# Masking the causal diagonal on GpSimd, after the exponential, instead of with products on TensorE before it

### Which function is being tuned?

```python
def attention(x, wq, wk, wv, wo):          # 32 heads, 8 key/value heads, head size 128
    q, k, v = x @ wq.T, x @ wk.T, x @ wv.T  # split into heads, rotary embedding on q and k
    ...
    scores = jnp.einsum('bhqd,bhkd->bhqk', q, k) / math.sqrt(HD)
    causal = jnp.tril(jnp.ones((S, S), dtype=bool))
    scores = jnp.where(causal, scores, jnp.finfo(scores.dtype).min)
    probs = jax.nn.softmax(scores, axis=-1)
    out = jnp.einsum('bhqk,bhkd->bhqd', probs, v)
    ...
    return out @ wo.T

x = _layernorm(x + attention(x, ...))       # x: (8, 2048, 4096) float32
row_scale = jnp.clip(jnp.mean(jnp.abs(weight), axis=1), 1e-08, None)
y = jnp.einsum('bsi,oi->bso', x, jnp.sign(weight / row_scale[:, None]))
out = _layernorm(x + y * row_scale * scale_param)
```

### Which lines change?

TensorE no longer adds the mask: a diagonal block is its one score product. ScalarE takes the exponential as before. A new step "select", right behind each diagonal "score" in the list, has GpSimd run one affine_select in place on the 128x128 diagonal squares of both blocks of the pair (128 partitions x 2 x 128 bf16) that writes 0 where the key comes later than the query, and raises a semaphore g_sel. The products with the values on TensorE and the additions on VectorE wait for g_sel on a diagonal pair, and for ScalarE on the others as before. GpSimd also goes on with what it had: it issues the loads of the weights, and multiplies the output of each group with the reciprocals (L977). The mask's load and its tensor are gone.

```diff
@@ -31,6 +31,12 @@
     h, i = divmod(p, 20)
     qc = max(q for q in range(4) if PAIRS0[q] <= i)
     return h, qc, 2 * (i - PAIRS0[qc])
+
+
+def select_no(p):
+
+    h, qc, j0 = pair_of(p)
+    return 2 * (h * 4 + qc) + (j0 - 4 * qc) // 2 if j0 >= 4 * qc else None
 
 
 def last_pair(gi):
@@ -103,6 +109,8 @@
         for i in range(n):
             for p in pairs[max(i - i0, 0) * len(pairs) // (n - i0):max(i + 1 - i0, 0) * len(pairs) // (n - i0)]:
                 steps.append(("score", p))
+                if pair_of(p)[2] >= 4 * pair_of(p)[1]:
+                    steps.append(("select", p))
                 if p:
                     steps.append(("acc", p - 1))
                 if len(scored) == 2:
@@ -193,7 +201,6 @@
     i_sp = dt("sp", [128, IC], F32, kind="ExternalInput").ap()
     i_cos = dt("ropecos", [128, S], F32, kind="ExternalInput").ap()
     i_sin2 = dt("ropesin2", [128, S], F32, kind="ExternalInput").ap()
-    i_tri2 = dt("trimask2", [128, 128], F32, kind="ExternalInput").ap()
     i_eye = dt("eye128", [128, 128], F32, kind="ExternalInput").ap()
     o_out = dt("out", [IC, 128, S], F32, kind="ExternalOutput").ap()
     d_at = dt("attn_scr", [NH, 128, S], BF16, kind="Internal").ap()
@@ -220,7 +227,7 @@
     l_ah, l_xn, l_xast = sems("l_ah", 10), sems("l_xn", 3), sems("l_xast", 3)
     l_xl, l_nst = sems("l_xl", 3), sems("l_nst", 3)
 
-    v_one, t_proj, v_mul, v_rope, a_vt = sem("v_one"), sem("t_proj"), sem("v_mul"), sem("v_rope"), sem("a_vt")
+    g_sel, v_one, t_proj, v_mul, v_rope, a_vt = sem("g_sel"), sem("v_one"), sem("t_proj"), sem("v_mul"), sem("v_rope"), sem("a_vt")
     t_ring, a_ring, a_rcp = sem("t_ring"), sem("a_ring"), sem("a_rcp")
     t_pv, a_pv = sem("t_pv"), sem("a_pv")
     v_sum, v_acc, v_accb, g_att = sem("v_sum"), sem("v_acc"), sem("v_accb"), sem("g_att")
@@ -241,7 +248,6 @@
     EYEB = en(nc.sbuf_tensor("eyeb", [128, 128], BF16))
     ONE128 = en(nc.sbuf_tensor("one128", [128, 128], BF16))
     ONE32 = en(nc.sbuf_tensor("one32", [128, 128], F32))
-    TRIMB = en(nc.sbuf_tensor("trimb", [128, 128], BF16))
     CSC = en(nc.sbuf_tensor("csc", [128, IC], F32))
     SPC = en(nc.sbuf_tensor("spc", [128, IC], F32))
 
@@ -345,9 +351,16 @@
     def item_stored(eng, n):
         eng.wait_ge(l_nst[n % 3], 16 * (n // 3 + 1))
 
+    def exponentials_ready(eng, p):
+
+        if select_no(p) is None:
+            eng.wait_ge(a_ring, RING["score", p] + 1)
+        else:
+            eng.wait_ge(g_sel, select_no(p) + 1)
+
     def tensor_program(t):
         t.wait_ge(v_one, 2)
-        t.wait_ge(l_const, 32)
+        t.wait_ge(l_const, 16)
 
         def start(p, c0, c1):
 
@@ -397,18 +410,14 @@
             for j in (j0, j0 + 1):
                 c0 = max(0, j - 4 * qc) * 128
                 po = (j % 2) * 512
-                diag = j >= 4 * qc
                 mm = t.matmul(ring_bank(e)[:, po + c0:po + 512], kt[:, j * 128:(j + 1) * 128],
-                              QT[gi % N_QT][:, c0:512], start=True, stop=not diag)
-                if diag:
-                    mm = t.matmul(ring_bank(e)[:, po + c0:po + c0 + 128], TRIMB[:], EYEB[:],
-                                  start=False, stop=True)
+                              QT[gi % N_QT][:, c0:512], start=True, stop=True)
             mm.then_inc(t_ring, 1)
 
         def product(p):
             h, qc, j0 = pair_of(p)
             gi, vb = h * 4 + qc, VB[(h // GQ) % 2]
-            t.wait_ge(a_ring, RING["score", p] + 1)
+            exponentials_ready(t, p)
             if j0 == 0:
 
                 t.wait_ge(a_ring, RING["turn", (h // GQ) * 2 + qc // 2] + 1)
@@ -549,7 +558,7 @@
             h, qc, j0 = pair_of(p)
             gi, pb = h * 4 + qc, PB[p % 3]
             c0, c1 = max(0, j0 - 4 * qc) * 128, max(0, j0 + 1 - 4 * qc) * 128
-            v.wait_ge(a_ring, RING["score", p] + 1)
+            exponentials_ready(v, p)
             if n_sum:
                 v.wait_ge(v_sum, n_sum)
             if gi >= 1 and j0 == 0:
@@ -935,7 +944,6 @@
 
     def gpsimd_program(g):
         g.dma_start(out=EYEB[:], in_=i_eye).then_inc(l_const, 16)
-        g.dma_start(out=TRIMB[:], in_=i_tri2).then_inc(l_const, 16)
         def weights_strip(n):
 
             src, i = {"q": i_wq, "k": i_wk, "v": i_wv}[STRIPS[n][0]], STRIPS[n][1]
@@ -976,6 +984,15 @@
                     g.wait_ge(l_att[gi % 2], 16 * (gi // 2))
             g.tensor_tensor(dst, PVS[gi % 2][:], RDB[gi % 2][:], op=ALU.mult).then_inc(g_att, 1)
 
+        def select(p):
+
+            h, qc, j0 = pair_of(p)
+            c0 = (j0 - 4 * qc) * 128
+            blocks = PB[p % 3][:, c0:c0 + 768].rearrange("p (b s) -> p b s", b=6)[:, 0:6:5, :]
+            g.wait_ge(a_ring, RING["score", p] + 1)
+            g.affine_select(blocks, blocks, pattern=[[0, 2], [1, 128]], compare_op=ALU.is_ge, fill=0.0,
+                            base=0, channel_multiplier=-1).then_inc(g_sel, 1)
+
 
         g.wait_ge(t_proj, 12)
         weights(0, 0)
@@ -989,6 +1006,8 @@
                 if TILES[x[1]][0] == "q":
                     w = TILES[x[1]][1]
                     g.dma_start(out=d_wo[w], in_=i_wo[w]).then_inc(l_wo, 16)
+            elif x[0] == "select":
+                select(x[1])
             elif x[0] == "norm":
                 normalize(x[1])
             elif x[0] == "sign" and x[1:] != (31, 1):
@@ -1052,15 +1071,12 @@
     sin2 = sinT.copy()
     sin2[0:64, :] *= -1.0
     sin2 = np.ascontiguousarray(sin2)
-    tri = np.where(np.arange(128)[:, None] <= np.arange(128)[None, :],
-                   0.0, -1.0e30).astype(np.float32)
-    tri2 = np.ascontiguousarray(tri.T)
     eye = np.eye(128, dtype=np.float32)
     shared = {
         "wq_s": _strips(L0_attn_wq), "wk_s": _strips(L0_attn_wk), "wv_s": _strips(L0_attn_wv),
         "wo_s": _strips(L0_attn_wo), "wf_s": _strips(L0_ffn_weight),
         "sp": np.ascontiguousarray(L0_ffn_scale_param.reshape(IC, 128).T),
-        "ropecos": cosT, "ropesin2": sin2, "trimask2": tri2, "eye128": eye,
+        "ropecos": cosT, "ropesin2": sin2, "eye128": eye,
     }
     per_core = []
     for b in range(8):
```

### What did one profiled run look like?

One profiled execution on the slowest core, in us unless ns is written; L12 is line 12 of the kernel. 1 busy time (PEld: TensorE's weight loads), 2 busy tenths in 40 slices (PEclk: granted clock), 3 DMA queues, 4 the chain that ended last, 5 costly groups with the idle time before them and its releaser, 6 DMA issues.

```text
span 3875.7 us, 60462 instructions; the slowest of 8 cores (3857.2 to 3875.7 us)
## 1 busy us (share of the span) xinstructions
PE 3706.8 (96%) x18852; PEld 1814.0 (47%) x18852; DVE 2433.3 (63%) x3600; ACT 1196.8 (31%) x1859; POOL 541.6 (14%) x815
## 2 busy tenths in 40 slices
PE   4889999999999999999998999999999999999896
PEld 1344444444444444444443444444444444444785
DVE  0377887878878788686772333344445566577876
ACT  0044555545455544545550000111111111100110
POOL 5011111111111111111110000111111111111120
PEclk8899999999999999999999999999999999999998
DMA  9744544545444534434365444589975667588875
GB/s 149 116 87 78 100 77 82 91 83 96 79 84 86 90 74 88 77 68 90 57 198 166 153 152 152 168 235 240 236 227 163 198 198 201 158 252 260 257 233 168
DMA packets 198776, 558.74 MB, mean 144 GB/s; under 512 B 25280, under 2 KB 52416, under 8 KB 183232
## 3 DMA queue, kind: packets, MB, share of 16 engines
q0 software_dynamic: 66096, 251.77, 30.8%
q1 hardware_dynamic: 132368, 303.11, 27.8%
HBM read 538.59 MB, written 184.03 MB: 186 GB/s over the span
## 4 chain that ended last, share of the span: by engine, by line
PE 81%; DMA 7%; DVE 5%; issue 3%; ACT 1%; SPq 1%; another core or an unknown queue 1%; POOL 0%; DVEq 0%; ACTq 0%; POOLq 0%
PE pj L374 31%; PE sr L475 24%; PE pj L475 12%; PE sr L401 6%; PE pv L422 5%; DMA out<-ny 3%; DMA xl<-yf_scr 1%; DMA xtb<-xt 1%; PE sr L363 1%; DVE tf L614 1%; SPq L841 1%; PE pj L363 1%; DVE yfb L628 1%; DVE yfb L685 1%; PE sr L431 1%
## 5 line engine op out<-in xcount | busy, mean ns | idle before, releaser
L374 PE MATMUL pj<-xtb,ws 128*128 128x512 bf16 x5760 | 1347.6, 380 | 3.4 <-DVE qt L542 3.2
L374 PEld LDWEIGHTS pj<-xtb,ws 128*128 128x128 bf16 x5760 | 559.6, 98 | 650.5 <-issue 11.2
L475 PE MATMUL sr<-xtb,sgb 128*128 128x512 bf16 (+1 forms) x3456 | 601.7, 336 | 8.1 <-DMA sgb<-sgn_scr 8.1
L475 PE MATMUL sr<-xtb,ws 128*128 128x512 bf16 x2688 | 584.4, 379 | 0.0
L744 ACT ACTIVATE pb<-sr 128x1024 bf16<-128x1024 f32 x384 | 388.9, 1019 | 293.8 <-PE sr L401 170.9
L475 PEld LDWEIGHTS sr<-xtb,sgb 128*128 128x128 fp8e4 x3456 | 337.7, 98 | 269.7 <-issue 12.8
L475 PEld LDWEIGHTS sr<-xtb,ws 128*128 128x128 bf16 x2688 | 263.2, 98 | 318.3 <-issue 1.9
L564 DVE TENSOR_TENSOR acc<-acc,pb 128x512 f32<-128x512 f32 (+1 forms) x512 | 335.2, 655 | 111.0 <-ACT pb L744 53.0
L401 PE MATMUL sr<-qt,kt 128*128 128x512 bf16 (+3 forms) x1280 | 354.5, 347 | 24.1 <-ACT pb L741 13.5
L801 ACT ACTIVATE sq<-xa 128x512 f32<-128x512 f32 x192 | 121.0, 630 | 806.9 <-DVE xa L631 546.1
L567 DVE TENSOR_TENSOR acc<-acc,pb 128x512 f32<-128x512 f32 (+2 forms) x544 | 313.7, 577 | 59.1 <-DVE acc L564 3.2
(11 more groups left out here) (105 smaller groups left out, 3027.3 us busy)
## 6 DMA issues: line engine op xcount, KB each, us to landing
ws<-wo_scr SPq DMA_DIRECT2D x64, 1024.0 KB, 6.3
sgb<-sgn_scr SPq DMA_DIRECT2D x128, 512.0 KB, 6.1
wf<-wf_s POOLq DMA_DIRECT2D x64, 512.0 KB, 5.7
wo_scr<-wo_s POOLq DMA_DIRECT2D x32, 1024.0 KB, 18.2
xn<-xt SPq DMA_DIRECT2D x128, 256.0 KB, 5.5
xa_scr<-xa POOLq DMA_DIRECT2D x128, 256.0 KB, 6.2
xl<-xa_scr SPq DMA_DIRECT2D x128, 256.0 KB, 6.5
y_scr<-ny POOLq DMA_DIRECT2D x128, 256.0 KB, 6.4
```

The source lines that it names most:

```text
L374: mm = t.matmul(proj_bank(tile), WS[n % 2][:, c * 128:(c + 1) * 128], rows(ch, c), start=(c == 0), stop=(c == IC - 1))
L475: mm = t.matmul(LATE_BANKS[u % 6][:, 0:width(u)], strip(n)[:, c * 128:(c + 1) * 128], rows(k, c, stage), start=(c == 0), stop=(c == IC - 1))
```

### How long did it take before?

| | |
|---|---|
| runs of the kernel | 3875.68, 3879.02, 4011.15 us; median 3879.02 us |
| the profiled execution: its time, its span | 3877.21 us, 3875.7 us |
| TensorE busy (share of the span) | 3706.8 us (96%) |
| VectorE busy | 2433.3 us (63%) |
| ScalarE busy | 1196.8 us (31%) |
| GpSimd busy | 541.6 us (14%) |
| chain that ended last, by engine | TensorE 81%, DMA 7%, VectorE 5%, issue 3% |

### What was expected?

TensorE, busy 392.96 of 400 us, was taken to bound attention with the projections beside it. From 3879 us, less 28 for mask products, plus 15 of TensorE idle, came 3866 us, range 3840 to 3905 us.

### Faster or slower?

Faster: a run takes 0.62% less time than it did.

| | before | after |
|---|---|---|
| median of the runs taken side by side | 3882.9 us | 3861.68 us |
| ratio | | 0.9938, 95% interval 0.9921 to 0.9954 |
| span of the profiled slowest core | 3875.7 us | 3853.8 us |
| from the 4th to the 124th finished group of 512 queries (30 heads), median of the 8 cores | 1732.7 us | 1712.0 us |

What follows compares the result with a forecast made beforehand.

Steps and rivals of the forecast that it cites:

- What goes, 28 us: TensorE in attention: 512 mask products removed, at 0.055 us between starts, are worth 28 us, not 113.
- A selection's time: GpSimd, between the exponential and its two readers: 256 selections of an estimated 0.65 us each, 170 us in all.
- VectorE held up: VectorE in attention: half the selections hold it up by 0.4 us, 50 us more, mostly absorbed by some 400 us spare.
- 15 us of TensorE idle: Where rotary embedding and reduction follow one another, VectorE falls behind, three buffers run out, ScalarE then TensorE wait: 15 us.
- the slower kernel that the prediction named as its rival: Attention: selections of 1.3 us or more hold VectorE nearly every time, about 3940 us; chance of over 2% slower 0.08.

### Why was the prediction right, and which term of it was wrong?

| | mean of 26 heads | mean of four heads | last head |
|---|---|---|---|
| before | 58.37 us | 53.63 us | 31.8 us |
| after | 57.63 | 53.59 | 32.8 |
| no mask and no selection | 57.61 | 53.53 | 32.2 |
| mask products and selections both | 58.39 | 53.72 | 32.7 |
| before, reductions of the four heads shortened | 58.39 | 50.44 | 31.8 |
| after, the same | 57.62 | 49.59 | 32.8 |

The table is worked out from the traces: time of one attention head. The four heads are those in which VectorE has two reductions of a weight, 3.66 us each, beside only 16 pieces of projection; the last head is the one beside which the output projection begins; the 26 are the others without the first.

**The main cause.** The kernel became about 24 us faster (ratio 0.9938, interval 0.9921 to 0.9954) because TensorE, which bounds attention, no longer does 512 mask products of 0.056 us. With the mask left out altogether, and no selection, the kernel took 0.9946 of the time before, and 30 heads of attention took 1712.0 us, as in the kernel after; with the mask products put back beside the selections 26 heads took 58.39 us on average, against 58.37 before. The gain in the heads stands and falls with the products, and the selections on GpSimd cost 1 to 2 us, half of it or more in the last head.

**What goes, 28 us: right.** The prediction priced a product by the distance to the next start (0.055 us) and not by its duration (0.22 us), and so took 28 us, not 113. Before the change the slots of 480 of these products, in 30 heads, sum to 26.8 us, 55.8 ns each, the same 56 ns in front of a score product of 384 columns as in front of one of 128; the kernel gained 24 us. By the durations it would have been wrong by a factor of four.

**A selection's time: near, on the high side.** It forecast 0.65 us, from GpSimd's multiplication of two float32 inputs. The median is 0.41 us and the mean 0.53 us, for one bf16 input and 256 columns.

**VectorE held up: mechanism right, size wrong.** It forecast 50 us more on VectorE, from half of the selections at 0.4 us each. Beside the mask products the selections made VectorE busy 17 us longer in 30 heads. The reason can be read from the timelines: where VectorE had started first, it was the selection that was held (0.80 us instead of 0.41) while the addition kept its 0.69 us. Over the 8 cores 909 of the 2048 selections began inside an addition with both inputs in SBUF; their median is 0.65 us, and the additions kept their time.

**The step that failed: 15 us of TensorE idle because the selections push VectorE behind.** This term had no working behind it, and it made the forecast gain 13 us where 24 were measured; the wide range took the difference in. Some time was lost, 4 us of the 28 by the whole times and some 7 us in 30 heads by the traces, but by something else. That the loss is of the size of the term at all is luck. Selections that nobody waits for, selections that are waited for, and no selections gave the same 30 heads: 1711.9, 1712.0, 1712.0 us. Beside the shorter work of TensorE they cost only in the last head, 0.7 us (32.8 against 32.2); beside the mask products they cost 1 us there and some 0.9 us in the 30 heads. Even three selections for each pair left the kernel at 0.9957 of the time before. Nothing was seen in that run of the slower kernel that the prediction named as its rival (3940 us, by 280 us more on VectorE and 90 us of idle TensorE, a term that has no working either). What was lost was lost at waits that were there already, and in the clock behind one of them. TensorE runs into these waits sooner when it has less to do, and waits longer: all its idle time in 30 heads was 21.7 us before, 25.9 after, 25.7 with no mask and no selection, and 22.3 with products and selections both. The largest part outside the four heads is the wait of the scores for ScalarE's reciprocal, which rose from 5.8 to 7.7 us, with the selections or without (7.6). And in the four heads where VectorE has two reductions of 3.66 us beside only 16 pieces of projection, TensorE stands still in any case, for 1.83 us before and 2.05 after. These heads gained 0.04 us each where the others gained 0.74. With their reductions shortened in both kernels they gained 0.85 us, and the two kernels' 30 heads lay 23.5 us apart instead of 20.7.

**What the prediction had not seen: the granted clock.** After such a stop the granted clock of TensorE was at its lower level, 1.2 GHz, for one stretch of 3.41 us in 13 of 32 cases before, and in 24 of 32 after. It was 23 with no mask and no selection, 24 with selections that nobody waits for, and 13 with the mask products and the selections both, so it went with TensorE's work and not with GpSimd's. A head with such a stretch takes 1.7 us more, so 11 cases more on 8 cores are about 2.3 us for a core, an estimate from these counts: two thirds of the 3.4 us that the four heads fell short. Together with the 4.2 us of additional idle time it makes an estimated 6.5 us of the 7.2 us that did not arrive in 30 heads (means of the cores). Compared at the same clock these heads gained 0.6 us each. Why the stretch follows more often when the stop is 2.05 us than when it is 1.82 was not tried, but it goes with the stops: with them taken away, the kernel after had one such stretch in 30 heads on 8 cores, and the kernel before none.

**VectorE and GpSimd at SBUF.** That the additions and casts of VectorE are held while GpSimd works is in the timelines (1.73 us instead of 0.69 beside a multiplication of 1.27 us). The Trainium skill, "GPSIMD Engine Reference", section "Specifications", says that GpSimd's interfaces to SBUF are shared with VectorE, with contention for instructions of VectorE that take two inputs from SBUF or run in a 2-port mode. By that rule the trace agrees: in the kernel after, a rotary addition with one input in PSUM that started inside a multiplication kept its 0.69 us, and the addition behind it, with both inputs in SBUF, took 1.12:

```profile
985.29 1.27 POOL L985 TENSOR_TENSOR attn<-pvs,rdb 128x512 bf16<-128x512 f32 x1
985.39 0.69 DVE L551 TENSOR_TENSOR qt<-tmp,pj 128x512 bf16<-128x512 f32 x1 [0.17 <-DVE pj L544]
985.99 1.12 DVE L573 TENSOR_TENSOR acc<-acc,pb 128x512 f32<-128x512 f32 x1
```

**What stays open.** Outside attention the kernels run the same instructions; the part from the last finished group of attention to the end took between 1843 and 1849 us in these profiles (median of the cores read), in no order that follows the change, which is why the heads tell more than the whole times do. The heads alone account for less than the 24 us, 20.7 us less 1.0; the rest lies within the interval and was not traced. The last head took 32.2 us with no mask and no selection and 31.8 us with the products: why it is not shorter without them was not tried. The runs of the two kernels with both masks and with shortened reductions before were too few for an interval.

### What carries over to other kernels?

Price a small matmul in a busy row by the distance between starts, and then look for the stages where TensorE already waits for another engine: there part of the saving becomes a longer wait, and a stretch at the lower clock can follow more often. Here four heads kept less than 0.2 of their 3.6 us. Work put on an idle engine between a producer and a reader that stands two steps later was nearly free here, 1 to 2 us for 256 selections; three times as many cost some 10 us more in the heads, 4 of them in the last one. Put no term for a new delay into a sum without naming the wait that it would lengthen. VectorE's busy time can rise beside GpSimd's work without the kernel's time following: here it rose by 17 us, and the 30 heads stayed the same.

### What did the runs show of the hardware?

- A selection of GpSimd over 128 x 256 bf16 took 0.41 us alone and up to 0.94 us beside VectorE; three for each pair still had a median of 0.41.
- Between GpSimd and an addition of VectorE with both inputs in SBUF the contention went both ways. An addition that began up to 0.05 us behind a selection took 0.92 us instead of 0.69 (median of 41 on the 8 cores); a selection that began 0.02 us behind an addition took 0.93 us instead of 0.41.
- Not all work of VectorE meets it: 209 selections that began inside a reduction of one bf16 input took 0.41 us (median), and an addition with one input in PSUM kept its 0.69 us inside a multiplication of GpSimd.
- A stop of TensorE of 1.8 to 2.1 us was followed by 3.41 us at the lower clock level in 13 of 32 cases before and 24 of 32 after, and the same stop on the same core was followed by it in one head and not in the next.
